# Graph layer and experts on one core: each tile of the second aggregation worked to its end at once, and routing reshaped

## The chip, the cores and the metric

One NeuronCore of a Trainium2 chip runs the program. The metric is the device time in microseconds (us) of one execution, the median of the runs.

## What is computed

1250 nodes with 512 features; 21250 edges sorted by target. A graph layer with two products, normed in groups of 64, is added to the input; then a layer norm, a choice of two out of 16 experts for each node, and the experts' sum. Cut to what matters:

```python
x1 = gcn(layernorm(x), W1, b1); z = gcn(relu(x1), W2, b2)      # gcn: sum over edges of x[src]*norm, then @ W + b
zk = z.reshape(n, 8, 64); x = x + (zk / max(sqrt(sum(zk*zk)), 1e-12)).reshape(n, 512)
h = layernorm(x); logits = h @ wg                               # 1250 x 16
top_vals, top_idx = top_k(logits, 2); w = softmax(top_vals)
for e in range(16): out += w_e * ((silu(h @ w0[e]) * (h @ w1[e])) @ wo[e])   # M = 1024
x + out
```

## The kernel before

The work is written out by hand for each engine, with semaphores between them; each engine works through its own list in order. `then(...)` makes VectorE wait for its own last instruction. Nodes lie in ten tiles of 128.

Count stage (up to about 70 us): for 40 pairs `w` of 16-node groups, VectorE writes 16-bit one-hots (`pair_one_hots`, L798, and `low_tiles`, L792, batches of eight edge tiles, `LEAD` of them ahead), TensorE multiplies them into a table of counts (`CT`), ScalarE copies it out. Between them, at set `w` (L335), come the degrees, their inverse roots on GpSimd (`rsqrt`, L465: a power of -1/2) and the variances of the first layer norm.

First aggregation (to about 131), then the two layers (to 347), then the second aggregation, L1393 to L1408: for tile `t`, TensorE adds twenty 512-column matmuls (`aggregate_out`), then turns the normed rows of tile t-4 (`turn_xn`, four transposes) and multiplies the logits of tile t-5 (`logits`), three banks in turn. VectorE reads the tile (`take_z`, L998), ScalarE squares it (L680), VectorE sums groups (L1019), GpSimd raises to -1/2 (L465), VectorE scales (L1029), adds the input (L1031), takes statistics (L1009 to L1011) and makes the normed row (`make_xn`, L1005), which SyncE stores and ScalarE, after the turn, copies (L683). The loop at L1015 interleaves three tiles: while tile t's power is awaited it runs `take_z(t + 1)`, `statistics(t - 1)` and `make_xn(t - 2)`.

Routing (about 411 to 444): VectorE makes the rests (`rest_weights`, L1041: the weight less its rounded form) of the first two weight pieces, takes the top two of all ten tiles (L1053 to L1061), TensorE ranks (L1426 to L1431), VectorE computes slots in blocks of 224 and twenty place one-hots (L1106), which TensorE multiplies with block one-hots (L1436, L1437) to an index table. GpSimd gathers the rows (`fetch`, L505), TensorE turns them (`turn_rows`, L1440), and VectorE has the tables of each block's expert and width on one partition (L1120 to L1139). SyncE issues the expert weights after these tables.

Experts (444 to the end): 16 blocks, each with six 1 MB pieces of weights, `gate_and_up`, `down` and a scatter-add of the rows to the output.

## Time and profile before

| | us |
|---|---|
| median of 3 runs | 885.27 (883.14 to 885.75) |
| the profiled execution, time | 884.73 |
| its span | 883.0 |
| TensorE busy in the span | 814.3 (92%) |
| VectorE | 619.6 (70%) |
| ScalarE | 425.9 (48%) |
| GpSimd | 265.0 (30%) |

The page's slices show where an engine pauses; the windows give busy time, instruction count and granted clock of a stretch; the timeline gives each instruction's start and length, and behind it in brackets how long its engine had been idle and what ended that. PE is TensorE, PEld its weight load, DVE VectorE, ACT ScalarE, POOL GpSimd, SP SyncE. In the experts' stage the chain of waits runs over TensorE, GpSimd and the scatter's DMA.

### The profile page before, as it was taken

The numbers are of one execution on the slowest core, as the hardware profiler recorded it, in microseconds if no ns is written. First come the engines' busy times: TensorE is split into PE (matmuls) and PEld (weight loads), VectorE is DVE, ScalarE is ACT, GpSimd is POOL, SyncE is SP. The second block draws the span as 40 slices with busy tenths as digits, with TensorE's granted clock in tenths as the row PEclk, the third lists the DMA queues.
The fourth block names the chain that finished last, engine by engine and source line by source line (L and its number), as shares of the span: only waits on it lengthen the run. The fifth ranks groups of instructions, "written<-read, shape, count | busy, mean of one in ns | idle before, by whom it ended". The sixth has DMA issues, their size and how long they took to land.

```text
span 883.0 us, 18833 instructions
## 1 busy us (share of the span) xinstructions
PE 814.3 (92%) x7260; PEld 723.7 (82%) x7301; DVE 619.6 (70%) x907; ACT 425.9 (48%) x611; POOL 265.0 (30%) x274
## 2 busy tenths in 40 slices
PE   1999989999999999996389899999999999999994
PEld 0667877777778777886289899999999999999994
DVE  6996475566655666777988968778777777676840
ACT  1733233344434444123167766666656667556640
POOL 4030010000000000331125845565564453454631
PEclk9999999999999999996589999999999999999997
DMA  4000200111001100634199978988887888878421
GB/s 140 1 2 1 96 1 1 48 48 48 18 30 48 48 0 1 241 135 166 25 323 375 361 246 285 291 272 255 269 263 274 272 245 246 264 263 270 113 41 20
DMA packets 73553, 133.42 MB, mean 151 GB/s; under 512 B 8364, under 2 KB 12792, under 8 KB 73524
## 3 DMA queue, kind: packets, MB, share of 16 engines
q1 hardware_dynamic: 66980, 119.85, 40.3%
q0 software_dynamic: 6544, 13.18, 6.5%
q8 instruction: 19, 0.31, 0.1%
q14 instruction: 10, 0.08, 0.0%
HBM read 122.69 MB, written 12.54 MB: 153 GB/s over the span
## 4 chain that ended last, share of the span: by engine, by line
PE 38%; issue 19%; POOL 16%; DMA 13%; DVE 9%; ACT 2%; POOLq 2%; SPq 0%; DVEq 0%; ACTq 0%
DMA out<-rows_out,idx_put 13%; PE ps L1356 7%; PE ps L1345 7%; POOL held L499 6%; PE ps L1257 5%; PE ps L1402 5%; PE ps L1342 4%; PE ps L1359 3%; DVE slots L798 2%; POOL idx_now L507 2%; POOL grow L511 2%; POOL idx_put L524 1%; POOL share_next L517 1%; POOL out L532 1%; POOL grow L510 1%
## 5 line engine op out<-in xcount | busy, mean ns | idle before, releaser
L1041 DVE TENSOR_TENSOR w_l<-raw,w_r 128x2048 bf16<-128x2048 f32 x96 | 217.7, 2282 | 1.6 <-ACT w_r L665 1.5
L665 ACT ACTIVATE w_r<-raw 128x2048 fp32r<-128x2048 f32 x96 | 181.4, 1907 | 0.7 <-DMA raw<-in_L_ffn_wo 0.7
L1471 PE MATMUL ps<-xT_l,w_r 128*128 128x0 bf16 x1024 | 155.7, 232 | 0.0
L1473 PE MATMUL ps<-xT_r,w_l 128*128 128x0 bf16 x1024 | 154.4, 233 | 0.0
L1466 PE MATMUL ps<-xT_r,w_r 128*128 128x224 f32 x1024 | 146.6, 286 | 2.8 <-DVE xT_l L1145 2.3
L1466 PEld LDWEIGHTS ps<-xT_r,w_r 128*128 128x128 f32 x1024 | 125.9, 194 | 1.4 <-issue 0.7
L1158 DVE TENSOR_TENSOR h_f<-ps,sil 128x448 f32<-128x448 f32 x64 | 39.9, 623 | 96.9 <-PE ps L1473 96.6
L1471 PEld LDWEIGHTS ps<-xT_l,w_r 128*128 128x128 bf16 x1024 | 96.7, 98 | 3.1
L465 POOL TENSOR_TENSOR pow_out<-pow_in,minus_half 128x9 f32<-128x9 f32 (+1 forms) x11 | 18.7, 1696 | 264.6 <-DVE pow_in L1021 261.5
L1473 PEld LDWEIGHTS ps<-xT_r,w_l 128*128 128x128 bf16 x1024 | 97.6, 97 | 0.1
L499 POOL TENSOR_TENSOR held<-ones 128x1 f32<-128x1 f32 x65 | 60.9, 937 | 102.7 <-DVE rows_out L1180 100.0
L648 ACT ACTIVATE z_f<-ps,b_now 128x256 f32<-128x256 f32 x80 | 37.7, 472 | 88.6 <-PE ps L1345 88.5
L1495 PE MATMUL ps<-hT_l,w_r 128*128 128x0 bf16 x512 | 78.1, 232 | 0.0
L1356 PE MATMUL ps<-W_r,z_r 128*128 128x512 f32 x160 | 75.3, 471 | 2.9 <-DVE z_l L966 2.9
L1497 PE MATMUL ps<-hT_r,w_l 128*128 128x0 bf16 x512 | 77.4, 233 | 0.0
L1345 PE MATMUL ps<-agg_l,W_b 128*128 128x256 bf16 x320 | 75.0, 275 | 0.0
L1345 PE MATMUL ps<-agg_b,W_l 128*128 128x256 bf16 x320 | 74.2, 273 | 0.0
L1493 PE MATMUL ps<-hT_r,w_r 128*128 128x224 f32 x512 | 73.3, 286 | 0.0
L974 DVE TENSOR_TENSOR yacc<-ps,yacc 128x512 f32<-128x512 f32 x80 | 54.5, 689 | 20.9 <-PE ps L1359 20.5
L703 ACT ACTIVATE sil<-ps 128x448 f32<-128x448 f32 x64 | 34.8, 544 | 70.3 <-PE ps L1473 70.2
L1356 PE MATMUL ps<-W_r,z_l 128*128 128x512 f32 x160 | 63.8, 399 | 0.0
L1493 PEld LDWEIGHTS ps<-hT_r,w_r 128*128 128x128 f32 x512 | 63.0, 194 | 0.0
(258 smaller groups left out, 1596.4 us busy)
## 6 DMA issues: line engine op xcount, KB each, us to landing
raw<-in_L_ffn_w SPq DMA_DIRECT2D x64, 1024.0 KB, 6.7
raw<-in_L_ffn_wo SPq DMA_DIRECT2D x32, 1024.0 KB
raw<-in_L_gnn_W SPq DMA_DIRECT2D x16, 512.0 KB, 3.9
x_in<-in_x SPq DMA_DIRECT2D x1, 2304.0 KB
x_re<-in_x SPq DMA_DIRECT2D x9, 256.0 KB, 2.8
xn_rows<-xn SPq DMA_DIRECT2D x9, 256.0 KB, 2.5
out<-xt SPq DMA_DIRECT2D x9, 256.0 KB
grow<-xn_rows,idx_now POOLq DMA_INDIRECT x34, 6.2
```

Of the source, the lines that this page charges most:

```text
L499: g.tensor_tensor(held[:, c:c + 1], ones[:, 0:1], ones[:, 0:1], ALU.mult)
L665: s.activation(w_r[:, m, half, :], raw[piece][:, :], ACT.Copy).then_inc(rounded[piece], 1)
L974: V.tensor_tensor(yacc[:, t, :], ps[:, t % 4, :], yacc[:, t, :], ALU.add).then_inc(y_done, 1)
L1041: V.tensor_tensor(w_l[:, m, half, :], raw[piece][:, :], w_r[:, m, half, :].bitcast(F32), ALU.subtract).then_inc(rested[piece], 1)
L1345: last = T.matmul(ps[:, 4 + (c * HQ + h) % 4, 0:ZC], w[:, k, cols], a[:, k, nodes], start=False, stop=k == KT - 1 and w is W1_l)
L1356: T.matmul(ps[:, t % 4, :], z[:, c % 2, h, a * P:(a + 1) * P], W2_r[:, h, :], start=h == 0 and z is z_r, stop=False)
L1466: T.matmul(into(j), w_r[:, mat, half, lo:lo + P], xT_r[:, k, :], start=j == 0 and k == 0, stop=False)
L1471: T.matmul(into(j).shape_from_register(wide), w_top[:, mat, half, 2 * lo + 1:2 * (lo + P):2], xT_l[:, k, :].shape_from_register(wide), sta ...
L1473: last = T.matmul(into(j).shape_from_register(wide), w_l[:, mat, half, lo:lo + P], xT_top[:, k, 1:2 * SLOTS:2].shape_from_register(every_o ...
L1493: T.matmul(into(c), w_r[:, 2, half, lo:lo + P], hT_r[:, m, :], start=c % 2 == 0 and m == 0, stop=False)
L1495: T.matmul(into(c).shape_from_register(wide), w_top[:, 2, half, 2 * lo + 1:2 * (lo + P):2], hT_l[:, m, :].shape_from_register(wide), start ...
L1497: last = T.matmul(into(c).shape_from_register(wide), w_l[:, 2, half, lo:lo + P], hT_top[:, m, 1:2 * SLOTS:2].shape_from_register(every_other),
```

## The change

- Second aggregation: VectorE takes each tile from reading to the centred row (`xc`, before the division by the standard deviation) in one go; the loop no longer mixes three tiles. The scaled row (`make_xn`) follows one tile later. The powers of the group sums (8 columns) and of the variance (1 column) are two instructions. TensorE turns the centred row two tiles behind the aggregation, and multiplies logits three behind.
- Logits come from centred rows, so the difference of the top two is multiplied with `rstd` before the exponential.
- The top two are taken for tiles 0 to 7 and for tiles 8 and 9 apart, `top(k, a, b)`. The first part of the former stands inside the loop at tile 9.
- The rests of the first two weight pieces are made inside the loop, after tiles 5 and 7, from a rounded copy that ScalarE writes in `first_r`.
- The place one-hots are four 16-bit instructions of five tiles each; the token number moves into the block one-hots.
- Block tables lie on 32 partitions (`owner`, `block_cols`), and TensorE turns them to one row. TensorE's first `turn_rows` now waits for the width table too, and the first gather reads the index table directly.
- Count stage: seven batches of `low_tiles` stand ahead of pair 3, and the variances come at pair 22, their power first in GpSimd's list.

```diff
-        DEG_0, ROW_0, COLS_0, TAKE_0, DINV_0, VARIANCES, DEG_1, SCL_0, ROW_1 = 17, 21, 24, 27, 30, 31, 33, 34, 37
-        DINV_MADE = (1, 3, 4)
+        DEG_0, ROW_0, VARIANCES, COLS_0, TAKE_0, DINV_0, DEG_1, SCL_0, ROW_1 = 17, 21, 22, 24, 27, 30, 33, 34, 37
+        DINV_MADE = (2, 3, 4)
+        FIRST_REST = (4, 6)
+        EARLY_TILES = NT - 2
+        GROUP_TILES = 5
+        EARLY_LOW, LOW_0, LOW_STEP = 7, 5, 3
...
             last_block = sp.value_load(block_expert[0:1, 32:33], min_val=X - 1, max_val=BMAX - 1)
             sp.wait_ge(tokens_known, 1)
             sp.wait_ge(st_gates, 32)
+            for piece in (W0A, W1A):
+                sp.wait_ge(rounded[piece], 1)
...
+            rsqrt(1, small[:, 0, :], small[:, 1, :], NT)
...
-            rsqrt(2, small[:, 0, :], small[:, 1, :], NT)
...
             for t in range(NT):
-                rsqrt(t + 5, pow_out[:, t % 2, :], pow_in[:, t % 2, :], G + 1)
-            rsqrt(NT + 5, pow_out[:, :, G], pow_in[:, :, G], 2)
+                rsqrt(2 * t + 5, pow_out[:, t % 2, :], pow_in[:, t % 2, :], G)
+                rsqrt(2 * t + 6, rstd[:, t:t + 1], var[:, t:t + 1], 1)
...
-            pool.wait_ge(slots_ready, 1)
             pool.wait_ge(st_xn[0], 16 * (NT // 2))
             pool.wait_ge(st_xn[1], 16 * (NT // 2))
             pool.wait_ge(st_gates, 32)
-            fetch(0)
+            pool.wait_ge(slots_ready, 1)
+            g.indirect_dma_start(out=grow[:, 0, :], **rows_at(xn_rows, idx_all[:, 0, :], 0)).then_inc(gath_a, 16)
+            g.indirect_dma_start(out=grow[0:SB, 1, :], **rows_at(xn_rows, idx_all[:, 0, :], 1)).then_inc(gath_b, 16)
...
+            def copy_xnT(t):
+                act.wait_ge(xnT_ps, t + 1)
+                s.activation(xnT[:, t % 2, :], ps[:, 2 + t % 2, :], ACT.Copy).then_inc(xnT_done, 1)
+
+            for t in range(NT):
+                act.wait_ge(o_read, t + 1)
+                s.activation(sq[:, t % 2, :], zn[:, t % 2, :], ACT.Square).then_inc(sq_out, 1)
+                if t >= 2:
+                    copy_xnT(t - 2)
+                if t == FIRST_REST[0]:
+                    act.wait_ge(ld_raw[W0A], 16)
+                    s.activation(first_r[:, :], raw[W0A][:, :], ACT.Copy).then_inc(first_round, 1)
+                if t == FIRST_REST[1]:
+                    act.wait_ge(ld_raw[W1A], 16)
+                    act.wait_ge(rested[W0A], 1)
+                    s.activation(first_r[:, :], raw[W1A][:, :], ACT.Copy).then_inc(first_round, 1)
+            copy_xnT(NT - 2)
+            act.wait_ge(o_ps, NT)
+            round_weights(W0A, 1)
+            copy_xnT(NT - 1)
+            round_weights(W1A, 1)
...
                 for w in range(AHEAD, NW):
-                    if w % 2 == 0 or w == AHEAD:
-                        low_tiles(LEAD + (w // 2 - 1) * BATCH, LEAD + w // 2 * BATCH)
+                    if w == AHEAD:
+                        low_tiles(LEAD, LOW_1)
+                    if w >= LOW_0 and (w - LOW_0) % LOW_STEP == 0:
+                        begin = LOW_1 + (w - LOW_0) // LOW_STEP * BATCH
+                        low_tiles(begin, begin + BATCH)
                     if w >= SETS:
                         v.wait_ge(c_built, w - SETS + 1)
...
             def make_xn(t):
                 if t >= 2:
                     v.wait_ge(st_xn[t % 2], 16 * (t // 2))
-                    v.wait_ge(xnT_ps, t - 1)
-                V.tensor_scalar(xn2[:, t % 2, :], xt[:, t, :], mv[:, t, 0:1], pow_out[:, t % 2, G:G + 1], ALU.subtract,
-                                ALU.mult).then_inc(xn_done, 1)
-
-            def statistics(t):
+                v.wait_ge(rsqrt_out, 2 * t + 6)
+                V.tensor_scalar(xn2[:, t % 2, :], xc[:, t % 2, :], rstd[:, t:t + 1], None, ALU.mult).then_inc(xn_done, 1)
+
+            def square_sums(t):
+                take_z(t)
+                v.wait_ge(sq_out, t + 1)
+                then(V.tensor_reduce(pow_in[:, t % 2, :], sq[:, t % 2, :].rearrange("p (g f) -> p g f", g=G), AX_X, ALU.add))
+                V.tensor_scalar(pow_in[:, t % 2, :], pow_in[:, t % 2, :], NORM_EPS ** 2, None, ALU.max).then_inc(rsqrt_in, 1)
+
+            def centre(t):
+                z = zn[:, t % 2, :]
+                groups = z.rearrange("p (g f) -> p g f", g=G)
+                v.wait_ge(rsqrt_out, 2 * t + 5)
+                then(V.tensor_tensor(groups, groups, pow_out[:, t % 2, :].unsqueeze(2).broadcast_to([P, G, GROUP]), ALU.mult))
+                v.wait_ge(ld_xre[t % 4], 16 * (t // 4 + 1))
+                then(V.tensor_tensor(xt[:, t, :], x_re[:, t % 4, :], z, ALU.add))
                 then(V.bn_stats(st6[:, t, :], xt[:, t, :]))
                 then(V.bn_aggr(mv[:, t, :], st6[:, t, :]))
-                return V.tensor_scalar(pow_in[:, t % 2, G:G + 1], mv[:, t, 1:2], LN_EPS, None, ALU.add)
-
-            V.memset(pow_in[:, :, :], 1.0)
-            take_z(0)
+                V.tensor_scalar(var[:, t:t + 1], mv[:, t, 1:2], LN_EPS, None, ALU.add).then_inc(rsqrt_in, 1)
+                if t >= 2:
+                    v.wait_ge(xnT_ps, t - 1)
+                V.tensor_scalar(xc[:, t % 2, :], xt[:, t, :], mv[:, t, 0:1], None, ALU.subtract).then_inc(xc_done, 1)
+
+            def rest_first(n):
+                piece = (W0A, W1A)[n]
+                m, half = PLACE[piece]
+                v.wait_ge(first_round, n + 1)
+                V.tensor_tensor(w_l[:, m, half, :], raw[piece][:, :], first_r[:, :].bitcast(F32), ALU.subtract).then_inc(rested[piece], 1)
+
...
+
+            def top(k, a, b):
+                logits = ps[:, 7, 0:EARLY_TILES * X] if a == 0 else ps[:, 0, 0:(NT - EARLY_TILES) * X]
...
-                    take_z(t + 1)
+                square_sums(t)
                 if t >= 1:
-                    statistics(t - 1)
-                v.wait_ge(rsqrt_out, t + 5)
-                if t >= 2:
-                    make_xn(t - 2)
-                then(V.tensor_tensor(groups, groups, pow_out[:, t % 2, 0:G].unsqueeze(2).broadcast_to([P, G, GROUP]), ALU.mult))
-                v.wait_ge(ld_xre[t % 4], 16 * (t // 4 + 1))
-                then(V.tensor_tensor(xt[:, t, :], x_re[:, t % 4, :], z, ALU.add))
-            statistics(NT - 1).then_inc(rsqrt_in, 1)
-            v.wait_ge(rsqrt_out, NT + 5)
-            make_xn(NT - 2)
-            make_xn(NT - 1)
-
+                    make_xn(t - 1)
+                if t == NT - 1:
+                    v.wait_ge(gate_ps, EARLY_TILES)
+                    top(0, 0, EARLY_TILES)
+                centre(t)
+                if t - 1 in FIRST_REST:
+                    rest_first(FIRST_REST.index(t - 1))
+            top(1, 0, EARLY_TILES)
...
             then(V.tensor_scalar(rt[:, 8, :], c16[:, 0:X], float(X), 65536.0, ALU.is_ge, ALU.mult))
             then(V.tensor_tensor(rt[:, 8, :], rt[:, 8, :], c16[:, 0:X], ALU.add))
-            for piece in (W0A, W1A):
-                rest_weights(piece, 1)
             v.wait_ge(gate_ps, NT)
...
             for k in range(2):
-                values = logits.rearrange("p (t e) -> p t e", e=X) if k == 0 else g3(1)
...
-            V.tensor_tensor(tops[:, 2, :], tops[:, 1, :], tops[:, 0, :], ALU.subtract).then_inc(exp_in, 1)
+                top(k, EARLY_TILES, NT)
+            make_xn(NT - 1)
+            then(V.tensor_tensor(tops[:, 2, :], tops[:, 1, :], tops[:, 0, :], ALU.subtract))
+            V.tensor_tensor(tops[:, 2, :], tops[:, 2, :], rstd[:, :], ALU.mult).then_inc(exp_in, 1)
             then(V.tensor_tensor(gate[:, 6, :], gate[:, 4, :], gate[:, 5, :], ALU.add))
             V.tensor_tensor(routed[:, 0:LW].rearrange("p (t e) -> p t e", e=X), g3(6), over(valid[:, :]), ALU.mult).then_inc(routes, 1)
...
-            blocks_of = oh_block[:, :, :].rearrange("p (k t) b -> p k t b", k=2)
-            V.tensor_tensor(blocks_of, bidx[:, :].unsqueeze(1).unsqueeze(1).broadcast_to([P, 2, NT, 32]),
-                            part[:, 1, :, :].unsqueeze(3).broadcast_to([P, 2, NT, 32]), ALU.is_equal)
-            for k in range(2):
-                for t in range(NT):
-                    V.tensor_scalar(oh_place[:, k * NT + t, :], place[:, :], part[:, 2, k, t:t + 1], tok[:, t:t + 1],
-                                    ALU.is_equal, ALU.mult).then_inc(place_ready, 1)
...
+            V.tensor_scalar(block_key[:, :, :], pairs(part[:, 2, :, :]), -ROUND, None, ALU.add)
+            then(V.scalar_tensor_tensor(place_key[:, :, :], pairs(part[:, 1, :, :]), -float(SLOTS), pairs(slotf[:, :, :]), ALU.mult, ALU.add))
...
+            then(V.tensor_tensor(in_pairs(oh_block[:, :, :]), numbers(bidx_h[:, :], 2 * NT, 32), twice(block_key[:, :, :], 32), ALU.is_equal))
+            V.tensor_tensor(in_pairs(oh_block[:, :, :]), in_pairs(oh_block[:, :, :]), twice(tok[:, :, :], 32), ALU.mult)
+            for j in range(0, 2 * NT, GROUP_TILES):
+                V.tensor_tensor(in_pairs(oh_place[:, j:j + GROUP_TILES, :]), numbers(place[:, :], GROUP_TILES, SLOTS),
+                                twice(place_key[:, j:j + GROUP_TILES, :], SLOTS), ALU.is_equal).then_inc(place_ready, 1)
...
+            v.wait_ge(cols_ps, 1)
+            V.tensor_copy(block_expert[0:1, 0:32], ps[0:1, 2, 0:32]).then_inc(blocks_ready, 1)
+            V.tensor_copy(block_width[0:1, :], ps[0:1, 2, 32:64]).then_inc(tokens_known, 1)
...
-                    if t >= 4:
-                        turn_xn(t - 4)
-                    if t >= 5:
-                        logits(t - 5)
+                    if t >= 2:
+                        turn_xn(t - 2)
+                    if t >= 3:
+                        logits(t - 3)
...
-                pe.wait_ge(place_ready, j + 1)
+                pe.wait_ge(place_ready, j // GROUP_TILES + 1)
...
+            pe.wait_ge(cols_ready, 1)
+            T.matmul(ps[0:1, 2, 0:32], block_cols[:, 0:1], ident[0:32, 0:32], start=True, stop=True)
+            T.matmul(ps[0:1, 2, 32:64], block_cols[:, 2:3], ident[0:32, 0:32], start=True, stop=True).then_inc(cols_ps, 1)
...
-            pe.wait_ge(blocks_ready, 1)
-            turn_rows(0)
```

## Rows read from the trace of the kernel before

**Rows 1.** Busy time of each engine and granted clock, in three stretches (us, busy and instructions)
```profile
354.00:400.00 46.00, 46.00 (x233) 38.73 (x232) 33.88 (x70) 7.90 (x14) 15.90 (x9) 1.00 0.54 190
400.00:444.00 44.00, 20.37 (x127) 17.72 (x126) 38.17 (x110) 13.20 (x15) 8.40 (x15) 0.56 0.27 83
407.00:412.00 5.00, 5.00 (x25) 5.00 (x25) 3.98 (x10) 2.40 (x2) 0.70 (x1) 0.50 0.41 151
```

**Rows 2.** The timeline, first tile of the second aggregation: start us, us, engine line op
```profile
353.00 0.75 DVE L998 SCALAR_TENSOR_TENSOR zn<-ps,dinv,b2b 128x512 f32<-128x512 f32 x1 [0.80 <-PE ps L1402]
...
354.45 0.69 DVE L1019 TENSOR_REDUCE pow_in<-sq 128x8 f32<-128x512 f32 x1 [0.70 <-ACT sq L680]
...
355.42 1.80 POOL L465 TENSOR_TENSOR pow_out<-pow_in,minus_half 128x9 f32<-128x9 f32 x1 [228.69 <-DVE pow_in L1021]
```

**Rows 3.** The timeline, VectorE as it takes up tile 7
```profile
387.97 0.75 DVE L998 SCALAR_TENSOR_TENSOR zn<-ps,dinv,b2b 128x512 f32<-128x512 f32 x1 [1.38 <-PE ps L1402]
```

**Rows 4.** The timeline, GpSimd and VectorE at the last tile
```profile
404.36 1.80 POOL L465 TENSOR_TENSOR pow_out<-pow_in,minus_half 128x9 f32<-128x9 f32 x1 [4.10 <-DVE pow_in L1021]
...
406.19 0.55 DVE L1005 TENSOR_SCALAR xn<-xt,mv,pow_out 128x512 f32<-128x512 f32 x1 [0.91 <-POOL pow_out L465]
...
406.65 0.69 DVE L1029 TENSOR_TENSOR zn<-zn,pow_out 128x512 f32<-128x512 f32 x1
...
409.04 0.15 DVE L1011 TENSOR_SCALAR pow_in<-mv 128x1 f32<-128x1 f32 x1
...
411.34 4.49 DVE L1041 TENSOR_TENSOR w_l<-raw,w_r 128x2048 bf16<-128x2048 f32 x2
```

**Rows 5.** Groups by form, GpSimd up to 440 us: the powers by width
```profile
L465 POOL TENSOR_TENSOR pow_out<-pow_in,minus_half 128x9 f32<-128x9 f32 x10 | 18.0, 1796 | 261.5 <-DVE pow_in L1021 261.5
...
L465 POOL TENSOR_TENSOR pow_out<-pow_in,minus_half 128x2 f32<-128x2 f32 x1 | 0.7, 698 | 3.1 <-DVE pow_in L1011 3.1
...
L465 POOL TENSOR_TENSOR small<-small,minus_half 128x10 f32<-128x10 f32 x1 | 5.4, 5387 | 3.1 <-DVE small L837 3.1
```

**Rows 6.** The timeline, TensorE from tile 8 to the logits
```profile
393.67 0.60 PE L1381 MATMUL ps<-ident,xn 128*128 128x128 f32 x4
...
399.56 0.60 PE L1381 MATMUL ps<-ident,xn 128*128 128x128 f32 x4
...
407.70 3.43 PE L1387 MATMUL ps<-wgs,xnT 128*128 128x16 f32 x16
```

**Rows 7.** The timeline, VectorE and TensorE, routing and the one-hots
```profile
416.39 0.32 DVE L1055 TENSOR_REDUCE tops<-ps 128x10 f32<-128x160 f32 x1 [0.56 <-PE ps L1387]
...
420.75 0.32 DVE L1064 TENSOR_TENSOR routed<-gate,valid 128x160 f16<-128x160 f32 x1
...
421.25 0.94 PE L1428 MATMUL ps<-routed,ones_h 128*128 128x160 f16 x10
...
428.09 5.04 DVE L1106 TENSOR_SCALAR oh_place<-place,part,tok 128x224 f16<-128x224 f16 x20
...
433.52 0.19 DVE L1109 COPY claim<-ps 128x28 f32<-128x28 f32 x1 [0.39 <-PE ps L1437]
```

**Rows 8.** The timeline, GpSimd and TensorE up to the first expert
```profile
434.76 1.63 POOL L510 DMA_INDIRECT grow<-xn_rows,idx_now  x1 [0.19 <-issue]
...
440.75 0.90 PE L1446 MATMUL ps<-ident,grow 96*128 96x96 f32 x4 [0.58 <-DMA grow<-xn_rows,idx_now]
...
443.91 2.05 PE L1466 MATMUL ps<-xT_r,w_r 128*128 128x224 f32 x8 [2.26 <-DVE xT_l L1145]
```

**Rows 9.** The page's part on DMA issues: KB each, median us to landing
```profile
grow<-xn_rows,idx_now POOLq DMA_INDIRECT x34, 6.2
```

**Rows 10.** The timeline, VectorE and TensorE in the stage that builds the counts
```profile
23.57 0.91 DVE L798 TENSOR_TENSOR slots<-iota_h,kw 128x1440 f16<-128x1440 f16 x1 [3.67 <-PE ps L1310]
...
61.50 0.16 DVE L842 TENSOR_TENSOR scl<-dinv,small 128x4 f32<-128x4 f32 x1 [1.85 <-POOL small L465]
...
70.59 0.53 PE L1257 MATMUL ps<-CTr,xs_r 128*128 128x512 f32 x1 [0.79 <-DVE xs_l L859]
```

More of the change, by code:

```diff
@@ L803, in pair_one_hots @@
                 one_hots(slots[:, w % SETS, :, :], kw[:, w * K:(w + 1) * K, :]).then_inc(oh_ready, 1)
+            LOW_1 = LEAD + EARLY_LOW * BATCH
+            assert all(min(ET, LOW_1 + (max(w - LOW_0, -1) // LOW_STEP + 1) * BATCH) >= min(ET, LEAD + w // 2 * BATCH)
+                       for w in range(AHEAD, NW))
             low_tiles(0, LEAD)
@@ new lines, in _ @@
+            g3 = lambda j: gate[:, j, :].rearrange("p (t e) -> p t e", e=X)
+            c3 = c16[:, :].rearrange("p (t e) -> p t e", e=X)
+            over = lambda ap: ap.unsqueeze(2).broadcast_to([P, ap.shape[1], X])
+            def top(k, a, b):
+                logits = ps[:, 7, 0:EARLY_TILES * X] if a == 0 else ps[:, 0, 0:(NT - EARLY_TILES) * X]
+                logits = logits.rearrange("p (t e) -> p t e", e=X)
+                values = logits if k == 0 else g3(1)[:, a:b, :]
+                then(V.tensor_reduce(tops[:, k, a:b], values, AX_X, ALU.max))
+                then(V.tensor_tensor(g3(2)[:, a:b, :], values, over(tops[:, k, a:b]), ALU.is_equal))
+                then(V.tensor_tensor(g3(3)[:, a:b, :], g3(2)[:, a:b, :], c3[:, a:b, :], ALU.mult))
+                then(V.tensor_reduce(tops[:, 7, a:b], g3(3)[:, a:b, :], AX_X, ALU.max))
+                then(V.tensor_tensor(g3(4 + k)[:, a:b, :], c3[:, a:b, :], over(tops[:, 7, a:b]), ALU.is_equal))
+                if k == 0:
+                    then(V.scalar_tensor_tensor(g3(1)[:, a:b, :], g3(4)[:, a:b, :], -3.0e38, logits, ALU.mult, ALU.add))
@@ new lines, in _ @@
+            then(V.tensor_scalar(col(2), col(1), 0.5, 0.25, ALU.mult, ALU.add))
+            then(V.tensor_scalar(col(3), col(2), ROUND, None, ALU.add))
+            then(V.tensor_scalar(col(2), col(3), -ROUND, 2.0, ALU.add, ALU.mult))
+            V.tensor_scalar(col(2), col(2), float(NARROW), float(SLOTS), ALU.max, ALU.min).then_inc(cols_ready, 1)
+            then(V.tensor_reduce(last_f[0:1, 0:1], rt[0:1, 5, :], AX_X, ALU.max))
+            V.tensor_scalar(block_expert[0:1, 32:33], last_f[0:1, 0:1], -1.0, None, ALU.add)
@@ L1521, in _ @@
             last_block = pe.value_load(block_expert[0:1, 32:33], min_val=X - 1, max_val=BMAX - 1)
+            aim(0)
+            turn_rows(0)
+            for piece in (W0A, W1A):
+                pe.wait_ge(rounded[piece], 1)
             begin(0)
```

135 lines of the change are left out of this document (54 added, 81 removed).

## The prediction

> **What bounds the kernel now.** I read the busy slices of the page first, then the windows. TensorE is busy almost everywhere except in one hole: from 354 to 400 us, in the second aggregation, it is busy without a break, and from 400 to 444 us it is busy 20.4 of 44 us while VectorE is busy 38.2 [rows 1]. That hole is what the change works on. Up to 400 us the pace is TensorE's: a tile with its four transposes and its logits takes 399.56 - 393.67 = 5.89 us [rows 6], and VectorE, taking up tile 7, has waited 1.38 us for it [rows 3]. After 400 us one serial chain runs: the statistics of the last tiles, turns and logits, top two, ranks, the place one-hots, the gather, the first expert's matmul at 443.91 [rows 8]. From there on TensorE sets the pace again, so what this chain wins or loses should pass to the end unchanged. The profiled execution took 884.73 us (span 883.0), 0.54 under the median of 885.27; the sum is made against 884.73.
>
> **The aggregation loop, where I expect the largest term.** Before, VectorE works on three tiles at once: it takes tile t+1 and makes the statistics of tile t-1 while ScalarE squares and GpSimd raises to the power for tile t. After, it does one tile from start to end: take z, wait for the square, sums, wait for the power, scale, add, statistics, variance, centred row. Only the scaling of the row before (make_xn of t-1) is left to fill the wait for the power. VectorE works in order, so the waits of one tile are now also its pace. I add one tile up:
> - take z to the start of the sums, over ScalarE: 354.45 - 353.00 = 1.45; sums and clamp to the start of the power: 355.42 - 354.45 = 0.97 [rows 2].
> - the power on 8 columns. It is not in the trace; 9 columns take 1.80 and 2 take 0.70 [rows 5]. These are the bounds; on the line between them 8 columns take 1.64, and that is nearest to the row of 9. GpSimd's next hand-over to VectorE takes 406.19 - (404.36 + 1.80) = 0.03 [rows 4].
> - scale, add, batch statistics and their aggregate, up to the variance: 409.04 - 406.65 = 2.39. The variance itself 0.15, then the centred row, of the form of make_xn, after which the next instruction starts 406.65 - 406.19 = 0.46 later [rows 4].
> Together 1.45 + 0.97 + 1.64 + 0.03 + 2.39 + 0.15 + 0.46 = 7.09 us a tile, against TensorE's 5.89 (and less in the first tiles, which have no turns). VectorE becomes the pace from tile 0 on. TensorE falls into step: its logits of tile t-3 need ScalarE's copy, which now stands behind the square of tile t-1. It stays about a tile ahead, so its waits cost nothing, and the two more turns and logits inside the loop are hidden too.
> Further in this loop: two early rests. A pair takes 4.49 us [rows 4], before it stood at 411.34 beside the logits that VectorE waited for; now it stands in the loop that sets the pace and costs 4.4. The first top two over eight tiles needs the logits of tile 7, which come only after ScalarE's square of tile 9: six operations under 0.36 us each (0.32 on 160 columns, [rows 7]), 2.0 us, of which the power hides a little: 1.6 on the path.
> So the last centred row is done at 353.0 + 9 x 7.09 + 4.4 + 1.6 + 7.2 = 430.0. Then turn, copy and logits of one tile: at the clock of 0.50 that TensorE has after 407 us [rows 1] sixteen logit matmuls of two tiles take 3.43 [rows 6], so 1.7 for one; 1.0 for the turn, between the 0.60 that it shows at the full clock [rows 6] and twice that; 0.7 for the copy, as VectorE waits for the square [rows 2]: 3.5 with the hand-overs, and the last logits stand at 433.5, against 416.39 before [rows 7]. That is 17.1 later.
>
> **The routing.** Before, from 416.39 to the end of the routed table at 420.75 + 0.32: 4.68 us. After, eleven operations on 32 columns (between the 0.15 of one column and the 0.32 of 160, [rows 4, 7]; I take 0.22): 2.4, the last row's scaling 0.46, two small ones 0.3, two of 160 columns 0.7: 3.9. Lag 17.1 - 0.8 = 16.3. The second top two of the first eight tiles runs while the last logits are awaited.
> Place one-hots: before, 20 operations in 5.04 us with TensorE just behind; the claims start 5.43 after the first [rows 7]. After, four operations in 16 bit, which are soon done; TensorE then is the limit with forty small matmuls. Ten of a like kind took 0.94 [rows 7], so forty take 3.8. With the keys and the block one-hots, now two operations ahead of it, I get 6.0 from the start of the keys where 6.4 were: 0.4 won. If TensorE's clock were full, 1.9 more.
> Gather: GpSimd's copy of the indices and the hold fall away, 0.6 us before the issue at 434.76; the gather is what the transposes at 440.75 waited for last [rows 8], so 0.6 is won. The block tables on 32 partitions end before the gather lands, now as before; this wins nothing on the path, but SyncE starts the expert's weight loads some 4 us earlier, in the middle of the gather. Both landed 440.75 - 434.76 = 5.99 us after the first issue; by the median of 6.2 for one [rows 9], issued after the 1.63 of the first [rows 8], it would be 7.8. The cost is between 0 and 1.8; I take 0, as both gathers will be mostly through. SyncE issues a 1 MB load just ahead of the gate rows, which the gather waits for too; about 5 us of one-hots hide that.
>
> **The count stage.** Five of VectorE's 16-bit writes move into the 3.67 us in which it waited before 23.57, and the power of the variances goes ahead of the first degrees, so the wait of 1.85 us at 61.50 goes [rows 10]. TensorE follows close behind with a pace of its own, so not all of it arrives at the first aggregation's matmul (70.59). Bounds 0 and 3.67 + 1.85 = 5.5; I take 1.5, near the 1.85. The power of 10 columns took 5.39 where 9 take 1.80, alone or beside 32-bit work of VectorE alike [rows 2, 4, 5]: it ran beside the 16-bit writes. The Trainium skill (GPSIMD Engine Reference, 8. Key points) says GpSimd shares its SBUF interfaces with VectorE and is held up by instructions with two SBUF inputs. That agrees for the 16-bit writes; beside 32-bit two-input work the rows show no loss. By the rule alone the 8-column power, with only a one-input scaling beside it, would be shorter than the line gives, and the sum would fall by up to the difference to the lower bound.
>
> **Sum.** 884.73 + 16.3 - 0.4 - 0.6 - 1.5 = 898.5 us. Unknowns about it: the power, 10 x (0.70 - 1.64) = -9.4 to 10 x 0.16 = +1.6; the clock in the tail, -1.7 for the turn and logits; the gather up to +1.8; the count stage -4.0 to +1.5. The lower end takes the power's whole bound alone, the upper one all that adds: 889 to 903.
>
> **Rivals.**
> A, the loop's latency does not become its pace (the other side): if the tile's chain kept within TensorE's 5.89, with rests and top two in its slack, the last aggregated tile would end at 399.6 + 2.7 (two more turns and logits at the full clock, 0.5 + 3.43/4 each) = 402.3, the row 7.2 + 0.7 later, logits at 413.8, routed at 417.7, 3.4 earlier than now; with 0.4, 0.6 and 1.5 the time is 878.8. It decides at a VectorE pace under about 5.7 us a tile with the rests counted apart. For it speaks only VectorE's wait of 1.38 [rows 3]; against it the waits in [rows 2, 4]. 0.10.
> B, TensorE's clock falls in the loop, because it now waits over a microsecond in every tile. At the clock of 0.50 its tile takes 11.8, more than 7.09; over three or four tiles 14 to 19 us more: 915. The loop now has 1.00 with TensorE always busy, the tail 0.50 with gaps [rows 1]. The Trainium skill (TensorE: Matmul & The Clock Gate, Part 1) says that the slow clock is the default and activity lifts it; work still fills most of each tile, which speaks against B. 0.05.
> C, the lag and the savings cancel (a short power, a fast tail, all of the count stage): 885. 0.05.
> The forecast, 898.5, has 0.80.
>
> **How the numbers follow.** A measurement of this kernel tells about 0.3% from no change, 2.7 us. Faster: A and a little of C, 0.11. Same: 0.05. Slower: 0.84. The range that holds 8 in 10 leaves out A, B and most of C: 887 to 904.
>
> **What would show it.** Right: the take-z instructions of tiles 1 to 5 follow each other at 7.0 to 7.1 us with no wait for TensorE; the last one near 421 - 1.5; power on 8 columns near 1.64; last logits near 432; the first expert's matmul some 14 us later than 443.91; from there the same time to the end. TensorE's waits in the loop named after ScalarE's copy. The sum is wrong if the take-z steps are under 6 us, if the power is far from 1.64, or if TensorE's clock is under 1 before tile 8.

## The result and the profile after

The changed kernel takes 900.83 us (median of 4 runs, 897.83 to 901.99) where the kernel before, run beside it, takes 885.09. The ratio is 1.0173, with a 95% interval of 1.0147 to 1.02. The profiled execution took 901.51 us, its span is 899.8; against the 884.73 and 883.0 of before that is 16.8 us more in either. The prediction was 898.5, between 887 and 904.

By the page TensorE is busy for 815.4 us (91% of the span, 92% before) and VectorE for 619.5 (69%, before 70%). These shares are nearly those of before and do not say where the 16.8 us went.

The windows of the changed kernel, with the columns of [rows 1]: us, then busy time and instructions of PE, PEld, DVE, ACT, POOL, then the granted clock, the DMA share and GB/s.

```profile
352.00:400.00 48.00, 40.62 (x203) 33.30 (x201) 31.66 (x64) 10.43 (x14) 16.34 (x13) 0.97 0.48 169
400.00:428.00 28.00, 18.81 (x85) 15.75 (x85) 20.19 (x40) 5.74 (x8) 8.17 (x7) 0.74 0.23 82
428.00:457.00 29.00, 9.26 (x76) 7.60 (x77) 19.84 (x83) 8.49 (x8) 5.06 (x11) 0.50 0.35 101
```

Before, TensorE was busy without a break up to 400 us [rows 1]. Now it is busy 40.6 of 48 us there, and the hole, with a granted clock of 0.50, begins at 428 instead of 400 (where it was 0.56 up to the first expert). The loop lasts until 428: up to 400 us its clock is 0.97, from there on 0.74.

The timeline of the changed kernel, VectorE and GpSimd in the first tiles; it answers to [rows 2].

```profile
351.51 0.75 DVE L1032 SCALAR_TENSOR_TENSOR zn<-ps,dinv,b2b 128x512 f32<-128x512 f32 x1 [0.89 <-PE ps L1448]
...
353.94 1.64 POOL L478 TENSOR_TENSOR pow_out<-pow_in,minus_half 128x8 f32<-128x8 f32 x1 [228.76 <-DVE pow_in L1045]
...
358.47 0.74 DVE L1032 SCALAR_TENSOR_TENSOR zn<-ps,dinv,b2b 128x512 f32<-128x512 f32 x1
...
360.88 1.82 POOL L478 TENSOR_TENSOR pow_out<-pow_in,minus_half 128x8 f32<-128x8 f32 x1 [1.93 <-DVE pow_in L1045]
...
362.73 0.69 DVE L1051 TENSOR_TENSOR zn<-zn,pow_out 128x512 f32<-128x512 f32 x1 [1.54 <-POOL pow_out L478]
...
365.59 0.75 DVE L1032 SCALAR_TENSOR_TENSOR zn<-ps,dinv,b2b 128x512 f32<-128x512 f32 x1
```

VectorE takes up tiles 1 and 2 7.12 us apart, and waits for the power, 1.75 us in tile 0 and 1.54 in tile 1. From tile 1 on it takes up each tile without a wait for TensorE, unlike in [rows 3].

The same view from tile 5 to the routed table, which answers to [rows 4] and the first rows of [rows 7].

```profile
394.10 2.28 DVE L1065 TENSOR_TENSOR w_l<-raw,first_r 128x2048 bf16<-128x2048 f32 x1
...
396.30 0.74 DVE L1032 SCALAR_TENSOR_TENSOR zn<-ps,dinv,b2b 128x512 f32<-128x512 f32 x1
...
419.89 0.74 DVE L1032 SCALAR_TENSOR_TENSOR zn<-ps,dinv,b2b 128x512 f32<-128x512 f32 x1
...
423.76 0.29 DVE L1075 TENSOR_REDUCE tops<-ps 128x8 f32<-128x128 f32 x1 [1.14 <-PE ps L1433]
...
428.30 0.48 DVE L1059 TENSOR_SCALAR xc<-xt,mv 128x512 f32<-128x512 f32 x1
...
430.63 1.89 PE L1433 MATMUL ps<-wgs,xnT 128*128 128x16 f32 x8 [0.69 <-ACT xnT L696]
...
432.63 0.19 DVE L1075 TENSOR_REDUCE tops<-ps 128x2 f32<-128x32 f32 x1 [1.95 <-PE ps L1433]
...
436.13 0.33 DVE L1110 TENSOR_TENSOR routed<-gate,valid 128x160 f16<-128x160 f32 x1
```

A rest of 2.28 us stands between two tiles, the first part of the top two in the last one (423.76), and the last logits are read at 432.63, 16.24 us later than at 416.39 [rows 7].

The same view from the keys to the first expert, which answers to the rest of [rows 7] and to [rows 8].

```profile
442.51 0.18 DVE L1147 TENSOR_SCALAR block_key<-part 128x40 f16<-128x40 f32 x1
...
443.77 2.69 DVE L1154 TENSOR_TENSOR oh_place<-place,place_key 128x1120 f16<-128x1120 f16 x4
...
447.34 0.19 DVE L1161 COPY claim<-ps 128x28 f32<-128x28 f32 x1
...
448.81 1.25 POOL L556 DMA_INDIRECT grow<-xn_rows,idx_all  x1 [19.63 <-DVE idx_all L1167]
...
453.86 0.90 PE L1491 MATMUL ps<-ident,grow 96*128 96x96 f32 x4
...
457.18 2.02 PE L1508 MATMUL ps<-xT_r,w_r 128*128 128x224 f32 x8 [2.41 <-issue]
```

The first expert's matmul starts at 457.18, 13.27 us later than before [rows 8]. The remaining 3.5 us arise behind it: the span ends 442.6 us after that matmul, 439.1 before. ScalarE's copies of `yT`, one pair for each block, show where. Only the step from the second block's to the third's has grown, from 27.3 to 31.0 us; all the later ones agree within 0.1 us. (The first pair comes 0.4 us sooner behind the first matmul than before, and the span ends 0.25 us later behind the last pair; together with the 3.7 of this block that is the 3.5.) This is that block in the changed kernel (ScalarE, GpSimd, VectorE, TensorE):

```profile
501.89 0.97 ACT L760 ACTIVATE yT<-ps 128x448 f32<-128x448 f32 x2
...
506.23 2.29 DVE L1098 TENSOR_TENSOR w_l<-raw,w_r 128x2048 bf16<-128x2048 f32 x1
...
506.34 2.23 POOL L540 COPY idx_put<-idx_all 128x2 int32 x1 [1.18 <-DMA out<-rows_out,idx_put]
...
510.83 2.28 DVE L1098 TENSOR_TENSOR w_l<-raw,w_r 128x2048 bf16<-128x2048 f32 x1
...
511.01 3.54 POOL L526 DMA_INDIRECT grow<-xn_rows,idx_now  x1 [0.32 <-issue]
...
514.86 2.53 POOL L527 DMA_INDIRECT grow<-xn_rows,idx_now  x1 [0.30 <-issue]
...
519.35 0.66 PE L1488 MATMUL ps<-ident,grow 128*128 128x128 f32 x4 [2.05 <-DMA grow<-xn_rows,idx_now]
...
523.44 0.90 PE L1491 MATMUL ps<-ident,grow 96*128 96x96 f32 x4 [3.44 <-DMA grow<-xn_rows,idx_now]
...
532.90 0.98 ACT L760 ACTIVATE yT<-ps 128x448 f32<-128x448 f32 x2 [3.93 <-PE ps L1541]
```

and this in the kernel before:

```profile
489.02 0.98 ACT L732 ACTIVATE yT<-ps 128x448 f32<-128x448 f32 x2
...
492.97 0.18 POOL L524 COPY idx_put<-idx_all 128x2 int32 x1 [0.67 <-DMA out<-rows_out,idx_put]
...
497.19 1.04 POOL L510 DMA_INDIRECT grow<-xn_rows,idx_now  x1 [0.32 <-issue]
...
497.95 2.28 DVE L1041 TENSOR_TENSOR w_l<-raw,w_r 128x2048 bf16<-128x2048 f32 x1
...
498.53 3.05 POOL L511 DMA_INDIRECT grow<-xn_rows,idx_now  x1 [0.30 <-issue]
...
506.94 0.55 PE L1446 MATMUL ps<-ident,grow 96*128 96x96 f32 x4 [2.07 <-DMA grow<-xn_rows,idx_now]
...
516.36 0.98 ACT L732 ACTIVATE yT<-ps 128x448 f32<-128x448 f32 x2 [4.26 <-PE ps L1497]
```

TensorE waits 2.05 + 3.44 us for the gather in the one, 2.07 in the other. TensorE's second transposes, those of `grow` with 96 rows, start 21.55 us after the `yT` above them, before 17.92: this is all of the growth but 0.04 us. The gather fetches `grow` in two halves, and GpSimd's two issues of it are what differs ahead of that. Before, the first runs from 497.19 and lasts 1.04 us; VectorE's weight rest (`w_l`) starts only at 497.95, and just the second issue lasts long. In the changed kernel GpSimd waited 0.5 us longer for the scatter's landing (1.18, not 0.67), its copy of `idx_put` lies beside one weight rest and takes 2.23 us, and the first issue starts at 511.01, 0.18 us behind the next rest (510.83): now it lasts 3.54, and the second begins 3.46 us later against `yT` than before (12.97 us after it, not 9.51).

The Trainium skill (SBUF — State Buffer, Who interferes with whom) says that a VectorE instruction with two SBUF inputs and a GpSimd instruction that reads SBUF exclude each other, and whichever starts first keeps the other out to its end. `w_l` has two SBUF inputs and the issue reads its indices there; 3.54 us for an issue that starts behind the rest, against 1.04, agree with that in the main. They leave 0.4 us over: 2.10 us of the rest were still to come, and 1.04 behind them make 3.14. The other direction is not seen: before, the first issue still ran as the rest started at 497.95, and the rest took its 2.28 us all the same. The same section of the Trainium skill tells of a probe in which a `tensor_tensor`, which is what `w_l` is, did not stall the generation of a DMA's descriptors; here the issues beside it took 2.53 to 3.54 us.

### The profile page after: what moved, and what is told of

Same layout as the page of the kernel before. It is cut to its first block, busy times and chain, and to the rows that moved or that the text cites. A ratio compares the mean times of both kernels' runs of the same rounds, so it can differ in the third digit from the quotient of the medians.

```text
span 899.8 us, 18853 instructions
## 1 busy us (share of the span) xinstructions
PE 815.4 (91%) x7264; PEld 723.1 (80%) x7305; DVE 619.5 (69%) x914; ACT 429.0 (48%) x613; POOL 271.7 (30%) x282
## 4 chain that ended last, share of the span: by engine, by line
PE 33%; issue 20%; POOL 17%; DMA 13%; DVE 13%; ACT 2%; POOLq 2%; SPq 0%; ACTq 0%; DVEq 0%
DMA out<-rows_out,idx_put 13%; PE ps L1401 7%; PE ps L1390 7%; POOL held L515 6%; PE ps L1302 5%; PE ps L1387 4%; PE ps L1404 3%; POOL idx_now L523 2%; POOL grow L527 2%; POOL pow_out L478 2%; DVE slots L826 2%; PE ps L1350 2%; POOL idx_put L540 1%; POOL grow L526 1%; POOL out L548 1%
## 5 line engine op out<-in xcount | busy, mean ns | idle before, releaser
L1098 DVE TENSOR_TENSOR w_l<-raw,w_r 128x2048 bf16<-128x2048 f32 x94 | 213.3, 2283 | 0.9 <-ACT w_r L682 0.9
L478 POOL TENSOR_TENSOR pow_out<-pow_in,minus_half 128x8 f32<-128x8 f32 x10 | 18.0, 1802 | 250.4 <-DVE pow_in L1045 250.4
```

Source lines behind the costliest of these rows:

```text
L1098: V.tensor_tensor(w_l[:, m, half, :], raw[piece][:, :], w_r[:, m, half, :].bitcast(F32), ALU.subtract).then_inc(rested[piece], 1)
```

## The experiments

All are compared with the kernel before on the same chip.

**Loop interleaved by one tile.** The changed kernel; the statistics and the centred row of tile t-1 move into VectorE's wait for the power of tile t.

```diff
                 if t >= 1:
-                    make_xn(t - 1)
+                    centre(t - 1)
+                if t >= 2:
+                    make_xn(t - 2)
...
-                centre(t)
+                add_input(t)
```

> The changed kernel, with VectorE's loop alone taken apart again: the statistics, variance and centred row of tile t-1 stand in the wait for tile t's power. Theory (the loop's latency of 7.13 us a tile is its pace): a tile then costs 1.45 + 0.97 + 1.85 + 1.44 = 5.7 us, the last take-z comes near 407 instead of 419.9, the last logits near 418.5 instead of 432.6, and the time falls by about 14 us, to 887. Rival (the early rests, turns and logits inside the loop cost the time): all of them are still there, so under 5 us are won, 896 or more.

Measured: 886.27 us, ratio 1.0008 (0.9984 to 1.0032), span 887.1. VectorE at tiles 2 and 3, and at the last logits:

```profile
363.09 0.75 DVE L1034 SCALAR_TENSOR_TENSOR zn<-ps,dinv,b2b 128x512 f32<-128x512 f32 x1
...
368.75 0.75 DVE L1034 SCALAR_TENSOR_TENSOR zn<-ps,dinv,b2b 128x512 f32<-128x512 f32 x1
...
419.87 0.19 DVE L1079 TENSOR_REDUCE tops<-ps 128x2 f32<-128x32 f32 x1 [1.54 <-PE ps L1441]
```

A tile takes 5.66 us, and the last logits are there at 419.87 instead of 432.63. The serial order, with its empty waits for the power, did set the pace, and it is 12.8 us of the loss. The third block still takes 30.9 us: there too the first issue of the gather starts 0.18 us behind a rest and takes 3.55 us.

**The power twice.** The changed kernel, with each 8-column power done a second time into an unused tile.

```diff
+                g.tensor_tensor(spare[:, :], pow_in[:, t % 2, :], minus_half[:, 0:G], ALU.pow)
                 rsqrt(2 * t + 5, pow_out[:, t % 2, :], pow_in[:, t % 2, :], G)
```

> The changed kernel with each tile's power on 8 columns done twice by GpSimd, the first into a spare tile. Theory (serial chain): a tile costs 1.6 to 1.8 us more, 8.8 to 8.9 in all, and the time rises by 16 to 18 us, to about 918. Rival (the power is hidden, TensorE or ScalarE sets the loop's pace): under 4 us more.

Measured: 913.73 us, ratio 1.0305 (1.0245 to 1.0365). GpSimd in tile 1:

```profile
362.26 1.82 POOL L512 TENSOR_TENSOR spare<-pow_in,minus_half 128x8 f32<-128x8 f32 x1 [1.92 <-DVE pow_in L1048]
...
364.06 1.62 POOL L479 TENSOR_TENSOR pow_out<-pow_in,minus_half 128x8 f32<-128x8 f32 x1
```

VectorE's wait grows from 1.54 to 3.14 us and the tile from 7.12 to 8.72, so GpSimd's work reaches the end in full. The first expert starts 14.6 us later than in the changed kernel. That the time is 4 us below the theory shows in two places: the last tile's top two now fits into the wait, and the third block is back to 29.0 us.

**Rests late.** The changed kernel; the rests of W0A and W1A leave the loop and stand in VectorE's wait for the first gather.

```diff
-                if t - 1 in FIRST_REST:
-                    rest_first(FIRST_REST.index(t - 1))
...
+            for piece in (W0A, W1A):
+                rest_weights(piece, 1)
             take_xT(0)
```

> The changed kernel, but the rests of the first two weight pieces are made after the block tables, where VectorE waits 5 us for the gather. Theory (the loop is VectorE's, so whatever stands in it costs its full length): 4.4 us fewer, 896.4. Rival (the loop has slack, as it had before): no difference, 900.8.

Measured: 893.67 us, ratio 1.0113 (1.0055 to 1.0171), span 891.8. The first expert starts at 452.20, 5.0 us earlier (0.8 of it was there when the aggregation began), and its third block takes 27.7 us, 3.3 less. The two rests had cost their 4.4 us in the loop and cost 0.3 at most in the gather's wait. What is gained beyond that is the third block, which this edit doesn't touch: by its new alignment the first issue of the gather starts 0.77 us ahead of the rest again, and takes 1.04 us.

**Loads later.** The changed kernel; SyncE's first expert loads also wait until the first gathered block is turned.

```diff
             for piece in (W0A, W1A):
                 sp.wait_ge(rounded[piece], 1)
+            sp.wait_ge(xT_round, 1)
```

> The changed kernel, but SyncE issues the first expert loads only after ScalarE has rounded the first turned rows, about as late against the first expert matmul as before the change (1.2 us ahead of it, not 4.5). The experts' stage took 442.6 us after the change and 439.1 before, all of the difference in the third block, where a gather came late. Theory (the earlier loads cause it): about 3.5 us fewer, 897.3. Rival (it comes from how GpSimd's scatter and gather fall against the loads, whatever their start): no change, 900.8, or the stall in another place.

Measured: 898.19 us, ratio 1.0139 (1.0085 to 1.0193). The interval holds both expectations. In the trace the loads start 4.3 us later. GpSimd and TensorE in the third block:

```profile
510.00 1.04 POOL L527 DMA_INDIRECT grow<-xn_rows,idx_now  x1 [0.32 <-issue]
...
520.58 0.90 PE L1492 MATMUL ps<-ident,grow 96*128 96x96 f32 x4 [2.90 <-DMA grow<-xn_rows,idx_now]
```

The first issue of the gather is the short one again, 8.18 us after `yT` as before. Still the block takes 29.4 us, 2.1 more than before with the same issues: the second half is used 0.8 us later, and from there to the next `yT` it takes 10.65 us, not 9.42, as TensorE's granted clock stays longer at 0.50 (0.88 over the block, before 0.94). So this run doesn't settle whether the earlier loads had shifted the scatter's landing, and it shows that the issue is not all that makes the block long.

**Both loop edits together.** Interleaved by one tile, and the rests late.

```diff
+                    centre(t - 1)
...
-                    rest_first(FIRST_REST.index(t - 1))
```

> The changed kernel with both earlier edits: its loop interleaved by one tile, and the rests of W0A and W1A taken out of the loop and done in the wait for the first gather. In the interleaved loop alone the two tiles with a rest still lasted 7.9 us against 5.7 us. Theory (each cost in the loop stands on the path by itself, and the wait for the gather covers the two rests): the first expert matmul at 439.7 us (444.5 us with the interleaving alone, less 4.4 to 4.9), then 439.6 us of experts, or 442.6 us if the third block waits for its gather as long as it did there; time 881 us, or 884 us with that stall. Rival (with a shorter loop the rests lie on the path at their new place): the first expert matmul stays at 444 us and the time at 886 us.

Measured: 880.53 us, ratio 0.9957 (0.994 to 0.9974). The time is that of the theory, its parts are not quite: the last logits come at 415.00 (4.9 us earlier than with the interleaving alone), the first expert only at 441.51, because TensorE waited 2.06 us more for the second half of the gather, which landed 5.4 us after its issue (with all three edits, below, this wait is not there); the third block took 25.2 us, less than either form that the theory allowed. Two misses cancel in this time.

**Gather first.** The changed kernel; GpSimd issues the gather of the next block but one ahead of its wait for the last scatter, not behind it; the first block's work stands ahead of the loop for that.

```diff
-            with pool.Fori(0, last_block) as b:
...
+            with pool.Fori(1, last_block) as b:
+                pool.wait_ge(share_ready, b + 1)
                 take_share(b + 1)
                 fetch(b + 2)
+                pool.wait_ge(rows_put, b * 32)
+                aim(b)
                 add_rows(b)
                 use_share(b + 1)
-                pool.wait_ge(rows_put, b * 32 + 32)
-                aim(b + 1)
```

> The changed kernel with one edit in the experts' stage: GpSimd issues the gather of the block after next ahead of its wait for the landing of the last scatter, not behind it (the first block taken out of the loop for that). Nothing ahead of the first expert matmul is touched. Theory (the 3.5 us by which the experts' stage is longer than in the kernel before come from the third block, where this wait and a 2.3 us weight rest of VectorE hold the issue of the gather up): the time from the second to the third block's yT falls from 31.0 us to 25 to 27 us, the experts' stage from 442.6 us to 437 to 439 us, the time from 900.8 us to 895 to 897 us. Rival (the gather's packets stand in the DMA queues behind the weight loads, whenever they are issued): the third block stays at 30 us or more and the time at 899 to 901 us.

Measured: 894.14 us, ratio 1.0107 (1.0083 to 1.0131), span 892.5, the first expert at 456.96. ScalarE at the second and third block, and GpSimd's issue between them:

```profile
501.83 0.98 ACT L768 ACTIVATE yT<-ps 128x448 f32<-128x448 f32 x2
...
509.21 1.05 POOL L526 DMA_INDIRECT grow<-xn_rows,idx_now  x1
...
525.72 0.98 ACT L768 ACTIVATE yT<-ps 128x448 f32<-128x448 f32 x2 [0.30 <-PE ps L1549]
```

The windows of this block, in this kernel, in the changed kernel and in the kernel before:

```profile
501.83:525.72 23.89, 23.62 (x304) 23.00 (x305) 20.50 (x19) 16.94 (x20) 20.75 (x14) 1.00 0.88 302
...
501.89:532.90 31.01, 25.48 (x305) 24.60 (x306) 23.65 (x20) 17.25 (x20) 22.35 (x21) 0.89 0.82 273
...
489.02:516.36 27.34, 25.24 (x305) 24.51 (x306) 23.65 (x20) 17.25 (x20) 19.32 (x18) 0.94 0.94 329
```

The block takes 23.9 us, 7.1 less than in the changed kernel, TensorE waits for no gather in it, and the experts' stage is 435.5 us long. It is more than I expected, for two reasons. The theory counted only the growth, and this takes the whole wait away: the second transposes start 5.4 us earlier. And TensorE's granted clock, which fell to 0.50 behind the wait in both other kernels, stays at 1.00, so that from these transposes to the next `yT` it takes 7.75 us, not 9.46.

**All three.** Interleaved loop, late rests, gather first.

```diff
+                    centre(t - 1)
...
-                    rest_first(FIRST_REST.index(t - 1))
...
+                pool.wait_ge(rows_put, b * 32)
```

> The changed kernel with all three edits: interleaved loop, rests in the wait for the first gather, gather of the block after next ahead of the wait for the scatter. Theory (the edits add up): first expert matmul at 439.7 us, experts' stage 437 to 439 us, time 877 to 880 us, faster than the kernel before (885 us) by 0.6 to 0.9%. Rival (the gather's place brings nothing): as with the two edits, 881 to 884 us.

Measured: 876.4 us, ratio 0.991 (0.9893 to 0.9928): the fastest kernel of this study. Last logits (VectorE) and first expert (TensorE):

```profile
414.69 0.19 DVE L1080 TENSOR_REDUCE tops<-ps 128x2 f32<-128x32 f32 x1 [1.54 <-PE ps L1442]
...
439.28 0.95 PE L1517 MATMUL ps<-xT_r,w_r 128*128 128x224 f32 x3 [2.41 <-DVE xT_l L1197]
```

The span is 8.6 us under that of before: 1.7 at the last logits (416.39 to 414.69), 2.9 from there to the first expert (27.5 to 24.6), 4.0 in the experts' stage (439.1 to 435.1). All of the 1.7 is there when the aggregation begins (its first tile is taken up at 351.19, before at 353.00), so the interleaved loop is as fast as the loop before, and not faster.

**Count stage alone**, in the kernel before.

```diff
+            rsqrt(1, small[:, 0, :], small[:, 1, :], NT)
             rsqrt_degrees(0)
-            rsqrt(2, small[:, 0, :], small[:, 1, :], NT)
...
+                    if w == AHEAD:
+                        low_tiles(LEAD, LOW_1)
```

> The kernel before with one part of the change alone: in the count stage the ten powers of the small tensor ahead of the degrees, and the low one-hots of tiles built seven batches at once and then one batch each third window. Theory (VectorE no longer waits 1.85 us for that power): the first aggregation's matmuls start 1.5 us earlier, at 69.0 us, and all that follows moves with them, 885 us to 883.3 us. Rival (the gain is taken back by the waits for windows and loads in the aggregation): the time stays at 885 us.

Measured: 882.91 us, ratio 0.9978 (0.9964 to 0.9991). TensorE at the first aggregation:

```profile
69.04 0.50 PE L1262 MATMUL ps<-CTr,xs_r 128*128 128x512 f32 x1 [0.79 <-DVE xs_l L861]
```

It starts 1.55 us earlier than at 70.59 [rows 10], at the same 69.04 as in the changed kernel, and VectorE takes up the first tile of the second aggregation 1.54 us earlier. All of it arrives. (The span of this execution, 878.5, is lower by more than that, as its third block took 25.6 us.)

**Gather first, in the kernel before.** The edit of above and nothing else.

```diff
+                pool.wait_ge(rows_put, b * 32)
+                aim(b)
...
-                aim(b + 1)
```

> The kernel before with one edit alone: GpSimd issues the gather of the block after next ahead of its wait for the landing of the last scatter. Theory (the wait in the third block stands in the kernel before too, only shorter, 27.3 us against 23.9 us with this order in the changed kernel): the third block's yT comes 3.4 us sooner, 885 us to 881.5 us. Rival (in the kernel before the gather comes in time by its weight loads, and what is left of the third block is loads): the block stays at 27 us and the time at 885 us.

Measured: 880.83 us, ratio 0.9954 (0.9939 to 0.9969), the third block 23.85 us. The wait was in the kernel before as well; the change only lengthened it. Of the 3.5 us won here 1.8 are the earlier start of the second transposes and 1.7 the clock behind them, which stays at 1.00.

**Places tile by tile**, in the changed kernel.

```diff
-            for j in range(0, 2 * NT, GROUP_TILES):
-                V.tensor_tensor(in_pairs(oh_place[:, j:j + GROUP_TILES, :]), numbers(place[:, :], GROUP_TILES, SLOTS),
-                                twice(place_key[:, j:j + GROUP_TILES, :], SLOTS), ALU.is_equal).then_inc(place_ready, 1)
+            for j in range(2 * NT):
+                V.tensor_scalar(oh_place[:, j, :], place[:, :], place_f[:, j:j + 1], None, ALU.is_equal).then_inc(place_ready, 1)
```

> The changed kernel with the one-hots of the places written tile by tile again (20 writes of 160 columns from 32-bit scalars, released one by one), and the block one-hots as changed. Looked at in the trace, from the block keys (442.5 us in the changed kernel) to the first read of the claims (447.3 us). Theory (TensorE's pairs of matmuls last 0.11 us, less than VectorE's write of a tile, so VectorE's writes set the pace and the four 16-bit writes win their difference, 5.04 us to 2.69 us, less the tail of five pairs): the claims come 1.6 to 2.0 us later. Rival (the prediction's: TensorE's pairs at 0.19 us set the pace, so the form of the writes is worth little): 0.4 us later or less.

Measured in the trace (one run, 898.15 us, so nothing is said of the time). VectorE from the keys to the claims:

```profile
442.79 0.18 DVE L1147 TENSOR_SCALAR block_key<-part 128x40 f16<-128x40 f32 x1
...
444.03 3.84 DVE L1155 TENSOR_SCALAR oh_place<-place,place_f 128x224 f16<-128x224 f16 x20
...
448.69 0.19 DVE L1161 COPY claim<-ps 128x28 f32<-128x28 f32 x1
```

The claims come 5.90 us after the keys, 4.83 in the changed kernel: 1.07 us later, between the two expectations. VectorE sets the pace in both: the claims are read right behind its own work, without a wait for TensorE. The theory took the old form's 5.04 us for these writes (and gave them 160 columns, where they have 224). Twenty writes with one scalar take 3.84 us, not the 5.04 of the two-scalar form [rows 7], so moving the token number out of them had won 1.2 us by itself, less the 0.49 of the operation that it became.

## Why the prediction was right, and where it was wrong

| step | predicted | measured |
|---|---|---|
| count stage | -1.5 | -1.55 |
| one tile of the loop | 7.09 | 7.12 |
| two early rests | +4.4 | +4.4 (396.30 - 386.97 and 412.75 - 403.43, each less 7.12) |
| top two in the last tile | +1.6 | +1.7 (take z to the centred row 8.41, where tile 5 has 6.74) |
| last logits, count stage included | 432.0 | 432.63 |
| last logits to the end of the routed table | 3.9 | 3.8 |
| keys to claims | 6.0 (0.4 won) | 4.83 (1.55 won) |
| claims to the first expert | 0.6 won | 0.55 won |
| first expert matmul | 457.7 | 457.18 |
| from there to the end | 0 | +3.5 |

- **The loop** went as the sum said, with two errors that cancel. The power took 1.64 us only in tile 0, with nothing on VectorE beside it; in every later tile 1.81 to 1.83. The scaling beside it did not leave the power shorter than the line gives, as the prediction had read its rule, but longer. The variance and the centred row took 0.07 and 0.39 us to the next instruction, not 0.15 and 0.46. Rival A was out, since its pace needed less waiting than this order has; the interleaved loop reaches that pace, 5.66 us. Rival B came half true: one sign that the prediction had named for a wrong sum, a clock under 1 before tile 8, did appear. TensorE waited 3.14 us for ScalarE's copy up to 398.25, behind the first rest, and ran at the lower of its two levels, 1.2 GHz, for the logits there and into the next tile (granted clock 0.59 from 400 to 405 us), and again from 421.83 on (1.89 us for a tile's logits, 1.06 at 414.70). Between the tiles it cost nothing, since TensorE was far enough ahead. In the last tile the top two waited 1.14 us for logits at this level; by 1.89 - 1.06 up to 0.8 us of that tile's 1.7 are the clock's (an estimate). Rival C needed a short power and a fast tail, and neither came.
- **The turn and logits of the last tile** took 3.9 us from the next instruction behind the centred row (428.30 + 0.39 to 432.63), not 3.5: at the lower level the turn is 1.12 us and the logits 1.89, where I had 1.0 and 1.7.
- **The place one-hots** were mis-sized: I let TensorE set the pace at 3.8 us for forty matmuls. A pair of them, at the same clock of 0.50, starts every 0.11 us, so the twenty pairs take 2.2, and VectorE's 2.69 is the limit. The likeness to the ten matmuls of [rows 7] misled me: those move 160 columns each and these 32.
- **The gather** won the 0.55 us, but not by my reason. Its issue comes 1.47 us after the claims, where it came after 1.24, although copy and hold are gone from GpSimd's way; why it isn't earlier was not tried. What was shorter is the landing, 5.05 us from the first issue to TensorE's use, not 5.99. The cost of up to 1.8 us by the earlier loads did not come.
- **"From there the same time to the end"** was the step that failed, by 3.5 us. I treated the experts' stage as a fixed length behind the first matmul. Its third block isn't: it waits for a gather whose issue can fall ahead of or behind a weight rest of VectorE, by fractions of a microsecond in the landing of a scatter. The changed and the interleaved kernel have the long issue (3.54 us) and blocks of 31.0 and 30.9 us. That the issue stands in a bad place is shown by moving it (7.1 us shorter in the changed kernel, 3.5 in the kernel before). But the alignment is not all. In seven profiled executions, that of before among them, the two issues are alike (the first takes 1.04 us and starts 8.1 to 8.3 us after `yT`), and the block still takes 25.2 to 29.4 us: the second transposes start 17.4 to 19.6 us after `yT`, and from there to the next `yT` it takes 7.8 us where TensorE's granted clock stayed at 1.00, 9.4 where it fell (in the kernel before too), 10.65 with the loads later. Why the gather lands earlier or later behind equal issues is open. The loads' earlier start alone doesn't force the long issue: the kernels with the rests late and with the places tile by tile have the same early start and the short issue. Open is also why the scatter landed 0.5 us later in the profiled run of the changed kernel (the loads stand at the same distance from `yT` in both), and how often the long form comes in unprofiled runs.
- **That the time fell into the range** owes something to its width: no term of the sum stood for these 3.5 us, and the 0.5 us by which the first expert came earlier than forecast hid a little of them.

## What to carry to other kernels

When a loop on an in-order engine is rewritten to finish one tile before the next, add up its waits: each that was filled with the neighbour's work is now part of the pace, and the cheap repair is to keep one step of the neighbour, here 12.8 us for an exchange of lines. Work that only fills waits belongs where the waiting still is after the change. And an order in which an issue stands behind a wait it doesn't need is worth looking for even where the profile shows no long wait, because its price jumps when the alignment moves, and because TensorE may run at its lower level for a while behind such a wait (here 1.6 to 2.8 us more).

## What the runs showed of the hardware beyond that

- GpSimd's small powers: 1 column 0.72 us, 8 columns 1.64, 9 columns 1.80 [rows 5]. What VectorE does beside them matters, and when. In the changed kernel a one-input operation of VectorE on 512 columns (`make_xn`, 0.48 us) still runs for 0.3 us as the power starts, and the 8 columns take 1.82. In the interleaved kernel the same operation begins 0.4 us before the power would have ended, and they take 1.75. In its tile 1 an operation of the same form and length, the centring, lies in the middle of the power, and costs nothing (the rows are below). In the kernel with the power twice the one beside the scaling takes 1.82 and the second, with VectorE idle, 1.62. So such an operation cost 0.11 to 0.18 us at the ends of a power and nothing in its middle. The Trainium skill (SBUF — State Buffer, Who interferes with whom) says that such a scaling can run in a mode in which it keeps GpSimd out; that it takes 0.48 us for 512 columns where two-input operations take 0.69 agrees. The prediction had put nothing on it. The 10-column power, moved to another place among VectorE's 16-bit writes, took 2.29 us instead of 5.39; why was not tried.

```profile
359.97 1.64 POOL L478 TENSOR_TENSOR pow_out<-pow_in,minus_half 128x8 f32<-128x8 f32 x1 [3.90 <-DVE pow_in L1047]
...
360.81 0.48 DVE L1063 TENSOR_SCALAR xc<-xt,mv 128x512 f32<-128x512 f32 x1
```

- TensorE's clock behind a wait, in the third block: a wait of 2.07 us for the gather's second half was followed by the lower level in the kernel before, one of 2.92 us in the kernel with the places tile by tile was not (1.00 throughout). The length of the wait alone does not decide.
- A comparison of 224 columns in 16 bit took 0.25 us with two scalar operands from SBUF (5.04 for 20) and 0.19 with one (3.84 for 20).
